# The third key tile of a four-layer cross-attention kernel: from two token halves packed side by side to one whole-array tile

## The chip, the cores and the metric

The kernel runs on all eight cores of one Trainium2 chip. Each core takes one of the eight batch elements and nothing passes between cores. The metric is the device time in microseconds (us) of the slowest core.

## What is computed

Four cross-attention layers follow one another; the residual `x` (112 tokens, 320 channels) passes through them, and each attends to the same context (375 tokens, 512 channels) with 20 heads of 16 channels:

```python
# every layer, in short
q = heads(x @ Wq);  k = heads(ctx @ Wk);  v = heads(ctx @ Wv)
out = merge(softmax(q k^T / 4) v) + small_part   # small_part: 4 or 8 extra tokens, own weights
x = out @ Wo + b + x
```

Layers 0 and 2 have two segments of context tokens with their own weights and their own softmax (77 text tokens, the others "ip" tokens: `L0_kip`, `L2_kip`). Layer 1 adds boxes and masks, layer 3 a norm of probabilities times context. Keys are computed in 320 channels x up to 375 tokens, which makes tiles of 128, 128 and 64 channels.

## The kernel before, in words

**Order.** A planner (`make_plan`) knows every step of the four layers with its engine, an assumed duration and what it waits for, and writes one fixed order for each engine. In the real run each engine takes its steps in that order and blocks at a step whose semaphores are not there yet; steps behind it wait as well. The planner charges SP 1.3 us for each packing step of key tile 1 and 1.3 * 2 us for each of tile 2. Since durations in the planner change, orders of engines may change too, also where no line of the step itself does.

**Pieces.** `piece` (L796 on) computes keys K(l, i), values V(l, c) and small parts into two PSUM banks that take turns. In layers 0 and 2 (`TWO`) a key tile is made in fp32: part 0 and part 1 are two context chunks each with the ip weights, all tokens from 77 on, and the 77 text tokens with `L0_k` or `L2_k` close it. A matmul in fp32 leaves two records in the trace. In layers 1 and 3 the weights are in `SPLIT`: ScalarE (ACT) rounds them to fp32r and GpSimd (POOL) keeps the rest, and a product is three fp32r matmuls for each of four chunks (L823), so 12 in all. Key tile 2 is the exception in every layer: it is made in fp32 straight from the loaded weights (L826 to L834), its 64 channels twice in the array, the first 188 tokens in columns 0 to 63 and the rest in columns 64 to 127.

```python
halves = [(w, t0, HALF, 0, t0), (w, HALF, m, 64, 0)]
...
last = mm(dst[p0:p0 + 64, d0:d0 + hi - lo], w[:, k, 256:C], ct[:, k, lo:hi],
          start=(k == 0), stop=(k == NCK - 1), tile_position=(0, p0))
```

**After a key tile.** ACT copies it to fp32r (`copy_piece`), VectorE (DVE) subtracts for the low part (`key_low`). In layer 0 ten `select_keys` steps on PE put keys into the packed form, two for each bank (u = 8 and 9 use tile 2, L928 to L936: four matmuls over 64 rows and 188 columns, with a wait of PE on itself, `k_half`, between the halves). In layers 1 to 3 SP does that with DMAs (`pack_keys`, L713 to L743): 6 for tile 1 (L739), 12 for tile 2 (L742; two for each of 3 row sets and 2 halves of heads), each set waiting for the copy or the low part. Heads 16 to 19 read what comes from tile 2.

**SP's queue after the packing of layer 1.** In order: 6 + 12 packing DMAs, `WO(1)` (output weights of layer 1, 800 KB in two DMAs, L718, waits for the output product y(0) of layer 0), `WQ(2)` (query weights, 480 KB, L757, waits for Q(1), the query product of layer 1, L891), then `L2_k` and `L2_kip` (640 KB each, two DMAs each, L707), `L2_v`, `L2_vip`. PE's order there: Q(1), rest of V(1), the small pieces, scores s(1,0) to s(1,7) (L953), b(1,0) (transposed scores, L1001), s(1,8), b(1,1), s(1,9), M(1,1) (L971), and then K(2,0), whose part 0 needs `L2_kip` (L839). Layer 3 has the same pattern, with `WO(2)` after y(1), `WQ(3)` after Q(2), then `L3_k`, whose rounding is a step of ACT.

Of the kernel before, what the change touches and what calls it, by code (L numbers as in the profile page):

```python
# [27 lines left out]
TXT = 77  # L28
# [8 lines left out]
NT = 3  # L37
GROUPS, GH = 5, 4
CHUNKS = GROUPS * NT
HALF = 188  # L40
# [73 lines left out]
def piece_parts(p):  # L114
    kind, l, i = p
    if kind == "K":
        return 3 if TWO[l] and i < 2 else 2
    return 2 if kind in ("V", "VT", "X", "G") else 1
# [13 lines left out]
def only_split(name):  # L132

    return name in SPLIT and not name.endswith("_k")
# [9 lines left out]
def split_piece(p):  # L144

    kind, l, i = p
    return kind == "G" or kind in ("K", "V", "VT") and piece_weights(p)[0] in SPLIT and not (kind == "K" and i == 2)
# [17 lines left out]
def even(n):  # L165
    return n + n % 2
# [99 lines left out]
def make_plan():  # L266
# [41 lines left out]
    def piece(p):  # L308
# [11 lines left out]
        for part in range(count):  # L320
            if kind == "K" and i == 2:
                us = us_pe(HALF, 2) + 0.1
            elif kind == "K" and TWO[l]:
# [30 lines left out]
        if kind == "K":  # L354
            wide = HALF if i == 2 else MAIN[l]
# [49 lines left out]
    def back(l):  # L405
# [12 lines left out]
        for u in range(PAIRS if l == 0 else 0):  # L418
            add("PE", "ks", l, u, us_half(TE, 2) + 0.05, [("kl", l, 1 if u < 8 else 2)] + (
# [89 lines left out]
def build(nc, ins, out_t):  # L509
    with ExitStack() as ctx:  # L510
# [21 lines left out]
        KC, KC2 = sb("k_parts", [128, 2, 2, TE], F32R), sb("k_parts2", [128, 2, HALF], F32R)  # L532
# [77 lines left out]
        select_zeros, select_step, k_half = sem("select_zeros"), sem("select_step"), sem("k_half")  # L610
# [42 lines left out]
        def key_tile(l, i):  # L653

            src = KVB[:, NTH["K", l, i] % 2, :]
            if i == 2:
                return src[:, 0:HALF], [KC2[:, n, :] for n in range(2)]
            return src[:, 0:TE], [KC[:, n, i, :] for n in range(2)]
# [38 lines left out]
        def _(sp):  # L697
# [22 lines left out]
            def pack_keys(l, n):  # L720
# [15 lines left out]
                for half in range(2):  # L736
                    rows = slice(HALF_AT * half + MROWS + r, HALF_AT * half + HROWS, len(KPARTS))
                    if i == 1:
                        sp.dma_start(KP[l % 2][rows, 0:8, :].bitcast(F32), KC[half:128:2, part, :, :].bitcast(F32)).then_inc(k_packed[0], 16)  # L739
# [37 lines left out]
        def _(pe):  # L777
# [6 lines left out]
            def piece(nth, part):  # L784
# [26 lines left out]
                if split_piece(p):  # L811
# [4 lines left out]
                    for k in chunks:  # L816
                        for n, (a, b) in enumerate(PARTS):
                            if kind == "K":
                                out, left, right = dst[:, 0:even(m)], WS[:, s % 2, a, k, 128 * i:128 * i + 128], CTS[:, b, k, 0:even(m)]
# [4 lines left out]
                elif kind == "K" and i == 2:  # L824
                    w = weight(key_weights(l)[0])
                    halves = [(w, t0, HALF, 0, t0), (w, HALF, m, 64, 0)]  # L826
                    for k in chunks:
                        for w, lo, hi, p0, d0 in halves:
                            last = mm(dst[p0:p0 + 64, d0:d0 + hi - lo], w[:, k, 256:C], ct[:, k, lo:hi],  # L829
                                      start=(k == 0), stop=(k == NCK - 1), tile_position=(0, p0))  # L830
                    if part == 1 and TWO[l]:
                        w = weight(key_weights(l)[1])
                        for k in range(NCK):
                            last = mm(dst[0:64, 0:TXT], w[:, k, 256:C], ct[:, k, 0:TXT],  # L834
                                      start=(k == 0), stop=(k == NCK - 1), tile_position=(0, 0))
                elif kind == "K" and part < 2:
                    w = weight(key_weights(l)[0])
                    for k in chunks:
                        last = mm(dst[:, t0:m], w[:, k, 128 * i:128 * i + 128], ct[:, k, t0:m],  # L839
                                  start=(k == 0), stop=(k == NCK - 1))  # L840
                elif kind == "K":
                    w = weight(key_weights(l)[1])
                    for k in range(NCK):
                        last = mm(dst[:, 0:TXT], w[:, k, 128 * i:128 * i + 128], ct[:, k, 0:TXT],  # L844
# [68 lines left out]
            def select_keys(u):  # L913
# [25 lines left out]
            def scores(l, h):  # L939
# [6 lines left out]
                elif h == 16:  # L946
                    pe.wait_ge(k_packed[1], 192 * l)
# [209 lines left out]
        def _(act):  # L1157
# [7 lines left out]
            def copy_piece(nth):  # L1165
# [3 lines left out]
                if kind == "K":  # L1169
                    if l:  # L1170
# [3 lines left out]
                        else:  # L1174
                            act.wait_ge(k_packed[i // 2], (192 if i == 2 else 96) * (l - 1))
# [382 lines left out]
        def _(pool):  # L1558
# [28 lines left out]
            for sel, n, p0 in ((SELK8, 8, 0), (SELK4, 4, 0), (SELK4, 4, 64)):  # L1587
                if p0:
                    pool.wait_ge(select_step, 1)
                last = select_matrix(g_, sel, KPARTS, n, p0)  # L1590
                if (n, p0) == (4, 0):
                    last.then_inc(select_step, 1)
# [173 lines left out]
```

## Time and profile before

| | us |
|---|---|
| median of 3 runs | 222.66 (222.11 to 222.88) |
| the profiled execution | 221.87 |
| its span on the slowest core (core 1) | 220.1 |
| spans of the eight cores | 208.3 to 220.1 |
| PE busy, of the span | 198.9 (90%) |
| DVE, ACT, POOL busy | 122.7, 107.3, 76.4 |
| mean granted TensorE clock, cores 1 and 3 | 0.933, 0.977 |

The profiled execution has 1.8 us around its span. Engines: PE is the matmul engine, PEld its weight loads, SPq the queue on which SP issues DMAs. "granted clock" is the share of TensorE's full 2.4 GHz that the chip gave: 0.50 is 1.2 GHz. In a row of a timeline or chain the first number is the start and the second the duration, both in us; square brackets hold the idle time of the engine before the row and what ended it.

### The profile page before, as it was taken

How to read it: one execution, taken by the hardware profiler on the slowest of the kernel's cores; microseconds unless marked ns; L12 is line 12 of the kernel's file. 1: busy time of each engine (PE TensorE's matmuls, PEld its weight loads, DVE VectorE, ACT ScalarE, POOL GpSimd, SP SyncE). 2: the span in 40 equal slices, each digit the busy share in tenths (PEclk: the TensorE clock that was granted, in tenths of full speed). 3: DMA queues.
4: the chain of work that ended last, by engine and by line, in shares of the span. 5: the costliest groups of instructions: out<-in, count | busy, mean ns of one | idle time of the engine just before them, and what ended most of it. 6: DMA issues, size and time to landing. Idle time of an engine off the chain costs nothing.

```text
span 220.1 us, 4734 instructions; the slowest of 8 cores (208.3 to 220.1 us)
## 1 busy us (share of the span) xinstructions
PE 198.9 (90%) x1738; PEld 166.5 (76%) x1738; DVE 122.7 (56%) x329; ACT 107.3 (49%) x259; POOL 76.4 (35%) x114
## 2 busy tenths in 40 slices
PE   7639999989999995899699997999999899999982
PEld 6338777569879963688589986888989788778871
DVE  6261426587956235159914157495424746599862
ACT  2001584487841176456510378676126885645430
POOL 9990041065760003236200008265000189852000
PEclk9857999999999999589859998899999999999997
DMA  6999577798045189500551692006750000000000
GB/s 159 266 275 310 195 159 262 207 239 273 5 107 139 34 241 283 192 3 0 118 98 36 172 306 109 3 3 135 113 166 0 0 3 0 4 1 3 0 0 26
DMA packets 12242, 25.56 MB, mean 116 GB/s; under 512 B 2320, under 2 KB 3772, under 8 KB 12220
## 3 DMA queue, kind: packets, MB, share of 16 engines
q1 hardware_dynamic: 12060, 25.24, 41.5%
q8 instruction: 14, 0.23, 0.4%
q0 software_dynamic: 160, 0.02, 0.1%
q14 instruction: 8, 0.07, 0.1%
HBM read 20.72 MB, written 0.14 MB: 95 GB/s over the span
## 4 chain that ended last, share of the span: by engine, by line
PE 64%; DMA 12%; DVE 12%; ACT 4%; issue 4%; SPq 2%; DVEq 0%; ACTq 0%
PE pieces L823 11%; DMA weights<-in_L_k 8%; PE scores_t L1001 6%; PE pieces L1096 6%; PE scores L953 5%; DMA weights<-in_L_kip 5%; PE pieces L850 4%; PE misc L891 4%; PE o_acc L1022 3%; PE pieces L839 3%; PE pieces L829 3%; PE scores L1044 3%; DVE neg_max L1388 2%; ACT q_packed L1159 2%; PE scores_t L1044 2%
## 5 line engine op out<-in xcount | busy, mean ns | idle before, releaser
L1388 DVE TENSOR_REDUCE neg_max<-scores 112x1 fp32r<-112x77 f32 (+2 forms) x120 | 43.1, 407 | 28.2 <-PE scores L953 27.4
L1250 ACT ACTIVATE probs<-scores_t 128x448 f32<-128x448 f32 (+3 forms) x60 | 31.6, 538 | 15.6 <-PE scores_t L1001 15.2
L1658 POOL TENSOR_TENSOR parts<-weights,parts 128x1280 fp32r<-128x1280 f32 x6 | 17.5, 2918 | 41.8 <-ACT parts L1159 41.8
L953 PE MATMUL scores<-k_packed,q_packed 114*112 114x368 f32 (+2 forms) x80 | 28.8, 393 | 2.0 <-DVE neg_max L1388 1.8
L1001 PE MATMUL scores_t<-q_packed,k_packed 114*128 114x224 f32 (+3 forms) x120 | 24.0, 299 | 1.0 <-ACT q_packed L1159 0.9
L1001 PEld LDWEIGHTS scores_t<-q_packed,k_packed 114*128 114x128 f32 (+3 forms) x120 | 19.3, 194 | 5.2 <-issue 3.8
L632 POOL TENSOR_TENSOR parts<-probs,parts 128x448 fp32r<-128x448 f32 (+1 forms) x12 | 13.8, 1162 | 22.7 <-ACT parts L1159 22.6
L1096 PE MATMUL pieces<-parts,gram 128*128 128x448 f32 (+2 forms) x90 | 21.3, 374 | 0.1
L823 PE MATMUL pieces<-parts,ctx_parts 128*128 128x320 f32 (+4 forms) x120 | 20.6, 317 | 0.0
L953 PEld LDWEIGHTS scores<-k_packed,q_packed 114*112 114x112 f32 x80 | 14.1, 183 | 7.7 <-issue 4.7
L839 PE MATMUL pieces<-ctx,weights 128*128 128x290 f32 (+1 forms) x32 | 13.6, 564 | 5.6 <-DMA weights<-in_L_kip 3.5
L823 PEld LDWEIGHTS pieces<-parts,ctx_parts 128*128 128x128 f32 (+4 forms) x120 | 17.5, 181 | 0.3 <-issue 0.3
L1096 PEld LDWEIGHTS pieces<-parts,gram 128*128 128x128 f32 (+2 forms) x90 | 15.5, 183 | 2.6 <-issue 0.7
L1159 ACT ACTIVATE q_packed<-scores_t 50x224 fp32r<-50x224 f32 x40 | 14.1, 352 | 4.5 <-PE scores_t L905 3.2
L1159 ACT ACTIVATE q_packed<-misc 2x224 fp32r<-2x224 f32 x40 | 13.9, 347 | 4.6 <-PE misc L971 3.6
L1022 PE MATMUL o_acc<-probs,v 128*21 128x112 f32 (+3 forms) x480 | 15.5, 262 | 0.3 <-ACT o_raw L1159 0.2
L839 PEld LDWEIGHTS pieces<-ctx,weights 128*128 128x128 f32 x32 | 7.5, 258 | 8.0 <-issue 7.0
L1502 DVE TENSOR_TENSOR weights<-pieces,probs 128x448 f32<-128x448 f32 (+1 forms) x15 | 9.2, 620 | 7.5 <-PE pieces L1096 4.8
L1022 PEld LDWEIGHTS o_acc<-probs,v 128*21 128x21 f32 (+3 forms) x480 | 11.5, 102 | 1.8 <-issue 0.8
L1159 ACT ACTIVATE k_parts<-pieces 128x376 fp32r<-128x376 f32 (+1 forms) x12 | 5.1, 427 | 15.7 <-PE pieces L844 11.5
L1159 ACT ACTIVATE v<-pieces 128x320 f32<-128x320 f32 (+5 forms) x13 | 5.2, 400 | 15.5 <-PE pieces L823 12.8
L1159 ACT ACTIVATE o_raw<-o_acc 128x224 f32<-128x224 f32 (+1 forms) x20 | 6.1, 305 | 13.0 <-PE o_acc L1022 13.0
(173 smaller groups left out, 376.8 us busy)
## 6 DMA issues: line engine op xcount, KB each, us to landing
k_packed<-k_parts SPq DMA_DIRECT2D x18, 188.0 KB, 4.1
weights<-in_L_k SPq DMA_DIRECT2D x8, 320.0 KB, 6.9
weights<-in_L_v SPq DMA_DIRECT2D x8, 320.0 KB, 7.7
weights<-in_S_k SPq DMA_DIRECT2D x8, 320.0 KB, 8.4
weights<-in_S_v SPq DMA_DIRECT2D x8, 320.0 KB, 6.7
wq<-in_L_q SPq DMA_DIRECT2D x4, 480.0 KB, 8.7
wo<-in_L_o SPq DMA_DIRECT2D x4, 480.0 KB, 4.9
ctx<-in_ctx SPq DMA_DIRECT2D x4, 375.0 KB, 8.8
```

Source lines behind the costliest of these rows:

```text
L632: e.tensor_tensor(PTS[0:r, g % 2, 1, i, :], PT[(GROUPS * 3 + g) % 3][0:r, i, :], PTS[0:r, g % 2, 0, i, :], ALU.subtract).then_inc(p_low[g ...
L823: last = mm(out, left, right, start=(k == 0 and n == 0), stop=(k == NCK - 1 and n == 2))
L839: last = mm(dst[:, t0:m], w[:, k, 128 * i:128 * i + 128], ct[:, k, t0:m], start=(k == 0), stop=(k == NCK - 1))
L953: mm(SB_[0:SQ, h % 2, 0:n], QP[0:XROWS, u, half, :], KP[l % 2][0:XROWS, u, 0:n], start=True, stop=True).then_inc(s_ready, 1)
L1001: last = mm(dst[:, t, :, :], KP[l % 2][0:XROWS, 2 * g + t, 128 * c:128 * c + r], QP[0:XROWS, 2 * g + t, :, :], start=True, stop=True)
L1022: last = mm(OT[32 * j:32 * j + VW, lo:lo + SQ], VA[l % 2][0:r, c, GH * g + j, :], PT[G % 3][0:r, c, j * SQ:(j + 1) * SQ], start=(c == 0), ...
L1044: last = mm(out_bank(l, t)[:, 0:SQ], wide(WOF, g, t), OTN[:, g, :], start=(g == 0), stop=(g == GROUPS - 1 and l < 3))
L1096: last = mm(KVB[0:r, k % 2, 0:GH * SQ], GM[0:rj, a, at:at + r], PTS[0:rj, g % 2, b, j, :], start=(j == 0 and n == 0), stop=(j == i and n = ...
L1159: return nc.scalar.activation(dst, src, ACT.Copy, scale=scale)
L1250: nc.scalar.activation(PT[G % 3][0:r, c, :], ST[0:r, n % 2, 0:GH * SQ], ACT.Exp, scale=SCALE).then_inc(exp_done, 1)
L1388: last = v.tensor_reduce(MX[:, h // GH, h % 2, h % GH // 2, s:s + 1], SB_[0:SQ, h % 2, t0:t1], AX.X, ALU.max, negate=True)
L1658: g_.tensor_tensor(WS[:, l % 2, 1, :, :], W[:, SLOT[SPLIT[l]], :, :], WS[:, l % 2, 0, :, :], ALU.subtract).then_inc(w_low, 1)
```

## The change

Key tile 2 becomes the last 128 channels (192 to 319, of which rows 64 to 127 are the wanted ones) with all tokens in one row, in the layout of tiles 0 and 1. So layers 1 and 3 make it with the split weights (12 fp32r matmuls of full width), and layers 0 and 2 with fp32 matmuls on the whole array in three parts. Layer 0's two last select steps become two matmuls each. SP's packing of tile 2 is 6 DMAs a layer, not 12, with twice the bytes each. The slots of `L1_k` and `L3_k` come free when the split is done, and the second use of a split buffer (`L2_v`) waits for K(1,2). The planner's figures follow.

```diff
-HALF = 188
 def piece_parts(p):
...
-        return 3 if TWO[l] and i < 2 else 2
+        return 3 if TWO[l] else 2
 def only_split(name):
-    return name in SPLIT and not name.endswith("_k")
+    return name in SPLIT
 def split_piece(p):
...
-    return kind == "G" or kind in ("K", "V", "VT") and piece_weights(p)[0] in SPLIT and not (kind == "K" and i == 2)
+    return kind == "G" or kind in ("K", "V", "VT") and piece_weights(p)[0] in SPLIT
...
-            if kind == "K" and i == 2:
-                us = us_pe(HALF, 2) + 0.1
-            elif kind == "K" and TWO[l]:
+            if kind == "K" and TWO[l]:
...
-                    add("SP", "kp", l, 3 * i + r, 1.3 * i, [made[KPARTS[r]], past("kcp", l - 1, PAIRS - 1),
-                                                            past("b", l - 2, CHUNKS - 1)], 0.5 * i, "kp")
+                    add("SP", "kp", l, 3 * i + r, 1.3, [made[KPARTS[r]], past("kcp", l - 1, PAIRS - 1),
+                                                            past("b", l - 2, CHUNKS - 1)], 0.5, "kp")
...
-        KC, KC2 = sb("k_parts", [128, 2, 2, TE], F32R), sb("k_parts2", [128, 2, HALF], F32R)
+        KC = sb("k_parts", [128, 2, NT, TE], F32R)
...
+        def key_channels(w, k, i):
+            at = (0, 128, C - 128)[i]
+            return w[:, k, at:at + 128]
...
                     else:
-                        for k in range(2):
-                            sp.dma_start(KP[l % 2][rows, 8:PAIRS, HALF * k:HALF * k + HALF].bitcast(F32),
-                                         KC2[64 * k + half:64 * k + 64:2, part, :].bitcast(F32)).then_inc(k_packed[1], 16)
+                        sp.dma_start(KP[l % 2][rows, 8:PAIRS, :].bitcast(F32),
+                                     KC[64 + half:128:2, part, 2, :].bitcast(F32)).then_inc(k_packed[1], 16)
...
-                elif kind == "K" and i == 2:
-                    w = weight(key_weights(l)[0])
-                    halves = [(w, t0, HALF, 0, t0), (w, HALF, m, 64, 0)]
...
                 elif kind == "K" and part < 2:
                     w = weight(key_weights(l)[0])
                     for k in chunks:
-                        last = mm(dst[:, t0:m], w[:, k, 128 * i:128 * i + 128], ct[:, k, t0:m],
+                        last = mm(dst[:, t0:m], key_channels(w, k, i), ct[:, k, t0:m],
                                   start=(k == 0), stop=(k == NCK - 1))
...
                 else:
-                    for k in range(2):
-                        if k:
-                            pe.wait_ge(k_half, u - 7)
-                        rows = slice(64 * k, 64 * k + 64)
-                        for part in range(2):
-                            last = mm(dst[:, HALF * k:HALF * k + HALF], SELK4[rows, part, t, :], KC2[rows, part, :],
-                                      start=(part == 0), stop=(part == 1))
-                        if k == 0:
-                            last.then_inc(k_half, 1)
+                    for part in range(2):
+                        last = mm(dst[:, 0:TE], SELK4[:, part, t, :], KC[:, part, 2, :], start=(part == 0), stop=(part == 1))
...
-                    pe.wait_ge(k_packed[1], 192 * l)
+                    pe.wait_ge(k_packed[1], 96 * l)
```

## Rows read from the trace of the kernel before

**Rows 1.** Cores: span and mean granted clock of cores 0, 1 and 3.

```profile
core 0: 215.2 us, clock 0.948
core 1: 220.1 us, clock 0.933
...
core 3: 208.3 us, clock 0.977
```

**Rows 2.** Timeline of PE, core 1, from the end of y(0) to K(2,0).

```profile
71.91 0.39 PE L1044 MATMUL scores_t<-o_heads,wo 128*128 128x112 f32 x2
...
73.94 2.16 PE L891 MATMUL misc<-xt,wq 128*128 128x112 f32 x18
...
83.75 0.59 PE L953 MATMUL scores<-k_packed,q_packed 114*112 114x368 f32 x2
...
88.84 2.32 PE L839 MATMUL pieces<-ctx,weights 128*128 128x298 f32 x4 [3.03 <-DMA weights<-in_L_kip]
```

**Rows 3.** Timeline of SP's queue, core 1, the packing of layer 1 and what follows.

```profile
67.30 8.08 SPq L742 DMA_DIRECT2D k_packed<-k_parts  x12
75.42 1.04 SPq L718 DMA_DIRECT2D wo<-in_L_o  x2
76.51 0.43 SPq L757 DMA_DIRECT2D wq<-in_L_q  x1
```

**Rows 4.** Windows, core 1: length, five engines' busy us (instructions), granted clock, DMA share, GB/s.

```profile
76.10:88.80 12.70, 9.54 (x76) 6.12 (x74) 5.58 (x11) 8.21 (x25) 2.06 (x5) 0.97 0.88 246
88.80:93.50 4.70, 4.66 (x13) 3.69 (x14) 0.99 (x2) 2.25 (x3) 1.59 (x1) 0.50 0.46 174
```

**Rows 5.** Timeline of PE: Q(1) and K(2,0) part 0 on core 0, K(2,0) part 0 on core 3.

```profile
72.93 2.16 PE L891 MATMUL misc<-xt,wq 128*128 128x112 f32 x18
...
86.71 2.18 PE L839 MATMUL pieces<-ctx,weights 128*128 128x298 f32 x4 [1.94 <-DMA weights<-in_L_kip]
...
83.69 1.23 PE L839 MATMUL pieces<-ctx,weights 128*128 128x298 f32 x4
```

**Rows 6.** Chain that ended last, core 1, layer 0: K(0,1) parts 1 and 2, K(0,2).

```profile
21.13 0.99 PE pieces L839 x4
22.12 0.85 PE pieces L844 x8
22.97 0.76 PE pieces L829 x7
...
24.12 0.59 PE pieces L829 x6
25.18 0.39 PE scores_t L905 x2
```

**Rows 7.** Chain that ended last, core 1: K(2,2), and what follows it.

```profile
108.82 1.45 PE pieces L829 x7
...
113.04 1.06 PE pieces L829 x6
...
115.00 0.87 PE o_acc L1022 x24
```

**Rows 8.** Chain that ended last, core 1: half of K(1,0), half of K(1,2).

```profile
51.52 1.02 PE pieces L823 x6
...
60.08 0.83 PE pieces L829 x8
```

**Rows 9.** Chain, core 1: two selects of tiles 0 and 1, one of tile 2.

```profile
30.71 0.69 PE scores_t L926 x4
...
39.99 0.38 PE scores_t L933 x2
40.41 0.44 PE scores_t L933 x2
```

**Rows 10.** Instructions on the key parts, core 1: ns min/median/max, first and last start.

```profile
L1159 ACT ACTIVATE k_parts<-pieces x12: 321/470/487, 16.5 to 151.8; 128x376 fp32r<-128x376 f32 x8, 128x188 fp32r<-128x188 f32 x4
```

**Rows 11.** Timeline of ACT, core 1: the rounding of the layer-3 key weights.

```profile
131.74 1.27 ACT L1159 ACTIVATE parts<-weights 128x1280 fp32r<-128x1280 f32 x1 [0.45 <-DMA weights<-in_L_k]
```

More of the change, by code:

```diff
@@ L354, in piece @@
         if kind == "K":
-            wide = HALF if i == 2 else MAIN[l]
+            wide = MAIN[l]
             add("ACT", "kc", nth, 0, us_act(wide), [done, past("kl", l - 1, i), past("kp", l - 1, 3 * i + 2 if i else 5),
@@ L418, in back @@
         for u in range(PAIRS if l == 0 else 0):
-            add("PE", "ks", l, u, us_half(TE, 2) + 0.05, [("kl", l, 1 if u < 8 else 2)] + (
+            add("PE", "ks", l, u, us_half(TE, 2), [("kl", l, 1 if u < 8 else 2)] + (
                 [("kcp", l, u - 2)] if u > 1 else [("qc", l, GROUPS - 1 - u), ("qd", l, GROUPS - 1 - u)]))
@@ L609, in build @@
         k_selected, k_copied = sem("k_selected"), [sem("k_copied_dve"), sem("k_copied_act")]
-        select_zeros, select_step, k_half = sem("select_zeros"), sem("select_step"), sem("k_half")
+        select_zeros, select_step = sem("select_zeros"), sem("select_step")
         q_select_ready, k_select_ready = sem("q_select_ready"), sem("k_select_ready")
@@ L653, in key_tile @@
         def key_tile(l, i):
[L655 to L658, printed above, removed]
+            return KVB[:, NTH["K", l, i] % 2, 0:TE], [KC[:, n, i, :] for n in range(2)]
+        def key_channels(w, k, i):
+            at = (0, 128, C - 128)[i]
+            return w[:, k, at:at + 128]
         def flat(t):
@@ L738, in pack_keys @@
                     if i == 1:
-                        sp.dma_start(KP[l % 2][rows, 0:8, :].bitcast(F32), KC[half:128:2, part, :, :].bitcast(F32)).then_inc(k_packed[0], 16)
+                        sp.dma_start(KP[l % 2][rows, 0:8, :].bitcast(F32), KC[half:128:2, part, 0:2, :].bitcast(F32)).then_inc(k_packed[0], 16)
                     else:
-                        for k in range(2):
-                            sp.dma_start(KP[l % 2][rows, 8:PAIRS, HALF * k:HALF * k + HALF].bitcast(F32),
-                                         KC2[64 * k + half:64 * k + 64:2, part, :].bitcast(F32)).then_inc(k_packed[1], 16)
+                        sp.dma_start(KP[l % 2][rows, 8:PAIRS, :].bitcast(F32),
+                                     KC[64 + half:128:2, part, 2, :].bitcast(F32)).then_inc(k_packed[1], 16)
             for kind, l, n in ORDER["SP"]:
@@ L818, in piece @@
                             if kind == "K":
-                                out, left, right = dst[:, 0:even(m)], WS[:, s % 2, a, k, 128 * i:128 * i + 128], CTS[:, b, k, 0:even(m)]
+                                out, left, right = dst[:, 0:even(m)], key_channels(WS[:, s % 2, a, :, :], k, i), CTS[:, b, k, 0:even(m)]
                             else:
@@ L823, in piece @@
                             last = mm(out, left, right, start=(k == 0 and n == 0), stop=(k == NCK - 1 and n == 2))
-                elif kind == "K" and i == 2:
-                    w = weight(key_weights(l)[0])
-                    halves = [(w, t0, HALF, 0, t0), (w, HALF, m, 64, 0)]
[L827 to L835, printed above, removed]
                 elif kind == "K" and part < 2:
@@ L843, in piece @@
                     for k in range(NCK):
-                        last = mm(dst[:, 0:TXT], w[:, k, 128 * i:128 * i + 128], ct[:, k, 0:TXT],
+                        last = mm(dst[:, 0:TXT], key_channels(w, k, i), ct[:, k, 0:TXT],
                                   start=(k == 0), stop=(k == NCK - 1))
@@ L1174, in copy_piece @@
                         else:
-                            act.wait_ge(k_packed[i // 2], (192 if i == 2 else 96) * (l - 1))
+                            act.wait_ge(k_packed[i // 2], 96 * (l - 1))
                     full, parts = key_tile(l, i)
@@ L1586, in _ @@
             pool.wait_ge(select_zeros, 2)
[L1587 to L1592, printed above, removed]
+            select_matrix(g_, SELK8, KPARTS, 8, 0).then_inc(select_step, 1)
+            pool.wait_ge(select_step, 1)
+            last = select_matrix(g_, SELK4, KPARTS, 4, 64)
             last.then_inc(k_select_ready, 1)
```

## Prediction, made before the change ran

> **What bounds the kernel now.** I read the spans of the cores first, then the chain that ended last, then the timelines of PE and of SP's queue around the longest wait of PE behind the start, and the windows there. The cores run the same program and end up to 11.8 us apart, the slow ones with the lower clock [rows 1]. PE is busy 90% of core 1's span, so nearly all that PE does lies on the path. One long gap remains: PE stands 3.03 us ahead of K(2,0), until `L2_kip` lands at 88.84 [rows 2], and after it the granted clock is 0.50 for a window of 4.66 busy us [rows 4], half of them lost: 2.33 us. On core 0 the same gap is 1.94 us and the first part still runs in 2.18 us; on core 3 there is no gap and it takes 1.23 us [rows 5].
>
> The load is late because of what is ahead of it on SP's queue. Twelve packing DMAs of key tile 2 hold SP from 67.30 to 75.38; only then goes `WO(1)` [rows 3], though y(0), for which it waits, ended at 72.30 [rows 2]. `WQ(2)` follows at 76.51 [rows 3], just after Q(1) ended at 76.10 [rows 2]. From 76.10 to 88.80 the DMAs move 246 GB/s with a busy share of 0.88 [rows 4]: this stretch is bound by bytes.
>
> **What the change removes on SP.** Six DMAs a layer go. Their pitch in layer 1 is 8.08 / 12 = 0.67 us [rows 3], so packing would end at 67.30 + 4.0 = 71.3 if a DMA with twice the bytes takes as long to issue, and at 75.4 as now if it takes twice as long. I take 71.3, since those of the same row must only be named in longer runs; the end at 75.4 is the third rival. `WO(1)` then waits for y(0), not for the packing: 72.8 with the 0.5 us of PE work below. `WQ(2)` cannot move: Q(1) ends at 76.10 + 0.5 = 76.6. What is gained is that 800 KB (128 partitions x 1600 floats) are out of the way. At 246 GB/s those are 3.3 us, so `L2_kip` could land at 88.8 - 3.3 + 0.1 = 85.6. The other end: `WO(1)`, `WQ(2)`, `L2_k` and `L2_kip` are 2.62 MB or 10.7 us; counted back from 88.8, data flow from 78.1, which is 2.7 us behind the issue of `WO(1)`. With `WQ(2)` first at 76.65, flow starts at 79.3, and 1.80 MB take 7.3 us: 86.6. I take 86.6, 2.2 us earlier than now, as the more careful of two near ends. In layers 2 and 3 the fewer DMAs buy little: `WO(2)` and `WQ(3)` wait for y(1) and Q(2), and the loads behind them cannot go sooner; what is packed from tile 2 is read only by heads 16 to 19. The slot of `L1_k` comes free earlier, but `L2_k` stands behind `WQ(2)` anyway, and the rounding of `L2_v`, which now waits for K(1,2) as well, waits longer for its load.
>
> **What that does to PE.** If K(2,0) stays where it is in PE's order, PE comes to it at 88.84 - 3.03 + 0.5 = 86.3 and waits 0.3 us. But the order is the planner's, and it now charges SP 1.3 us a packing step of tile 2, not 2.6. By its account the load lands sooner, so K(2,0) may be put ahead of b(1,0) to M(1,1), right behind s(1,7), which ended at 84.34 [rows 2]; PE would come to it at 84.8 and wait 1.8 us, and 1.5 us of work (84.34 to 85.81) would stand behind the load, not ahead of it. I take a wait of 1.3 us, three quarters of the way: 1.7 us less waiting, with 1.1 us of work put behind. What a microsecond of this wait is worth: at the least (3.03 + 2.33) / 3.03 = 1.8 us, from its own window alone [rows 2, 4]. At the most by the other cores: core 0 spends 215.2 - 75.1 = 140.1 us behind Q(1), core 1 220.1 - 76.1 = 144.0 [rows 1, 2, 5], 3.9 us more for 1.09 us more wait, 3.6 for one. I take 3.0, nearer to the end that has the whole span in it. So -5.2 + 1.1 = -4.1 us, between -2.0 and -7.0 or, if the order stays, up to -9.
>
> **What the new key tiles cost PE.** Layer 0: K(0,2) took 0.76 and then 1.06 us (24.12 to 25.18); K(0,1), which the new one copies, takes 0.99 for a part and 0.85 for the text [rows 6], so 2 x 0.99 + 0.85 = 2.83, +1.0 us. A select step of tile 2 took 0.38 + 0.44 us and of the other tiles 0.69 / 2 [rows 9]: twice -0.48, -1.0 us. Layer 0 comes out at +0.1. K(1,2) took 0.83 a half; in fp32r parts a half is 1.02 [rows 8]: +0.4 us, ahead of Q(1), which makes the 0.5 us used above. K(3,2): +0.4 us more. K(2,2) took 1.45 + 1.96 (113.04 to 115.00) [rows 7], mostly at the lower clock. At full clock the new one is 2.83: -0.6 against these rows. At half clock it is two parts of 2.32 [rows 2] and a text part of at most 1.7: +2.9. I take the +1.0 of layer 0, as both layers make the same matmuls. Nothing covers these terms, as PE has no gap in those stretches.
>
> The rows show that the packed halves of K(0,2) ran 0.76 us where the same columns on the whole array ran 0.99 [rows 6]. The Trainium skill (TensorEngine Tiling (Array Packing), Overview) lets two tiles with an output of at most 64 channels go up to twice as fast, which speaks against this change. By that rule an unpacked K(2,2) would cost +1.8 us and not +1.0; the row is nearer to a fifth or a quarter, and the sum goes by it.
>
> **ACT and DVE.** Four copies grow from 321 to some 470 ns [rows 10] and DVE's subtractions alike; cost nothing, as PE's other matmuls run beside them and the next user of the bank comes two pieces later. If that cover is gone, it is 0.15 us a layer on each. ACT's rounding of the layer-3 key weights already waits 0.45 us for its load [rows 11]; if the planner sets that step earlier too, the copies behind it (maxima into the queries) wait, and PE's b(2,0) with them. Between 0 and one such rounding, 1.27 us; I take 0.3, as that load itself does not move.
>
> **Sum.** -4.1 + 0.1 + 0.4 + 1.0 + 0.4 + 0.3 = -1.9 us. The profiled execution took 221.87 (span 220.1 and 1.8 around), 0.8 under the median; the same difference on the median 222.66 gives 220.8 us.
>
> **Rivals.** 1. The wait goes altogether: K(2,0) stays in place or the load lands at 85.6. Core 3, without a gap and 11.8 us shorter, speaks for it; against it, one core that still waits sets the time, and gaps differ from core to core. 2.7 us of wait less at 3.0 is -8.2, with the 2.2 us of tile costs -6.0: 216.7 us. Chance 0.25.
> 2. Slower: the load gains nothing, as all cores load at once and share what 246 GB/s now is. It decides where the flow behind `WQ(2)` falls under 1.80 MB in 88.8 - 79.3 us, 190 GB/s. For it: DMA share is already 0.88 [rows 4]. Against: 0.82 MB leave the same stretch, and the queue is nearly empty before. Then the 2.2 us of tiles stay, and the work put behind the load, up to 1.1, partly on top: +2.3, 225.0 us. Chance 0.23.
> 3. The change does not shorten SP: 6 DMAs of twice the bytes hold it as long as 12. `WO(1)` still goes at 75.4 and only the wait's cover grows, by the 0.5 us that PE comes later; the tile costs behind it, 1.7 us, remain: 224.0 us. Against it: the twelve carry few bytes each, so issuing and not moving sets their pitch. Chance 0.07.
>
> **How the numbers follow.** The forecast, that part of the wait goes and the tiles eat over half of it, has 0.45, with its own range of 219.0 to 222.4 from the value of a microsecond (1.8 or 3.6) and the ends of K(2,2). A measurement can tell 0.3% or 0.7 us from no change. Of the 0.45, 0.31 lie below 222.0 and 0.14 within. With 0.25 for rival 1, faster has 0.56; same 0.15, with 0.01 of rival 3; slower 0.29 from rivals 2 and 3. The range runs from 216.6, just past rival 1, to 224.6, short of the end of rival 2.
>
> **What would show it.** Right: six L742 DMAs in layer 1 that end near 71.3 on core 1, `WO(1)` within 0.5 us behind y(0), `L2_kip` landing near 10 us behind the end of Q(1) and not 12.7; PE's gap ahead of K(2,0) 0.3 to 1.8 us; K(2,2) near 2.8 us at full clock; a select of tile 2 near 0.35 us. Wrong: `L2_kip` as late behind Q(1) as before; the gap as long; half clock behind K(2,0) on the slowest core as now; or a new wait, ACT on the layer-3 key weights for over 1 us.

## The result, and the profile after

The changed kernel takes 213.44 us (median of six runs, 210.53 to 217.12) against 222.77 for the kernel before beside it: a ratio of 0.9557, 95% interval 0.9467 to 0.9647, 4.4% faster. The forecast was 220.8, and the range ended at 216.6. A second set of six gave 213.99 (213.20 to 214.52). Some executions are slowed on a few cores by a lower clock; ratios leave these executions out, and as the profiled execution of the first set is one of them (217.12), its core 1 is read below, which was not slowed, and the second set's profile for the largest span.

Spans, from the cores view of the changed kernel; they answer to [rows 1]:

```profile
core 0: 215.3 us, clock 0.958
core 1: 209.7 us, clock 0.958
...
core 3: 208.0 us, clock 0.984
```

The timeline of PE on core 1, Q(1), K(2,0) parts 0 and 1, Q(2) (L877 is the L891 of before, L825 its L839); it answers to [rows 2]:

```profile
72.20 2.16 PE L877 MATMUL misc<-xt,wq 128*128 128x112 f32 x18
...
85.51 1.48 PE L825 MATMUL pieces<-ctx,weights 128*128 128x298 f32 x4 [1.46 <-DMA weights<-in_L_kip]
...
88.20 1.97 PE L825 MATMUL pieces<-ctx,weights 128*128 128x298 f32 x4
...
112.45 2.16 PE L877 MATMUL misc<-xt,wq 128*128 128x112 f32 x18
```

The timeline of SP's queue on core 1, which answers to [rows 3]:

```profile
64.93 3.68 SPq L740 DMA_DIRECT2D k_packed<-k_parts  x6
70.56 0.83 SPq L717 DMA_DIRECT2D wo<-in_L_o  x2
74.39 0.33 SPq L755 DMA_DIRECT2D wq<-in_L_q  x1
74.76 2.18 SPq L706 DMA_DIRECT2D weights<-in_L_k  x2
```

And two windows of core 1, to the landing of `L2_kip` and behind it, which answer to [rows 4]:

```profile
74.36:85.51 11.15, 9.53 (x76) 6.13 (x75) 5.58 (x11) 8.21 (x25) 2.06 (x5) 1.00 0.80 235
85.51:90.20 4.69, 4.69 (x16) 3.72 (x17) 0.99 (x2) 2.47 (x4) 1.12 (x1) 0.64 0.32 112
```

The six packing DMAs take 3.68 us where twelve took 8.08, `WO(1)` follows y(0), and the wait ahead of K(2,0) is 1.46 us where it was 3.03. That much was forecast. The window behind the wait has a granted clock of 0.64, not 0.50; on three other cores the first part of K(2,0) still takes 2.31 to 2.33 us, as it did before. But the difference in time is larger than this can carry. From the start of Q(1) to the start of Q(2) core 1 now takes 40.25 us (112.45 - 72.20); before it took 48.13 (Q(2) started at 122.07 there). Over the eight cores this stage was 40.2 to 49.6 us (mean 45.5) and is 37.0 to 40.8 (39.0), while Q(2) to Q(3) stays at 39.0 and 39.2 in the mean and Q(3) to the end at 58.2 to 60.2.

Not all of that is time saved in the stage. Two parts of the values of layer 2, V(2), stand right ahead of Q(2) in the kernel before and right behind it in the changed one. PE on core 1, first before:

```profile
120.25 1.98 PE L823 MATMUL pieces<-parts,ctx_parts 128*77 128x320 f32 x12
122.07 2.15 PE L891 MATMUL misc<-xt,wq 128*128 128x112 f32 x18
```

and after (Q(2) is the row at 112.45 above):

```profile
114.37 1.97 PE L821 MATMUL pieces<-parts,ctx_parts 128*77 128x320 f32 x12
```

From row to row they are 1.8 us. The planner's new order moved them; the next stage now has them, and is hardly longer for it.

What else the load does not explain stands in the chain that ended last of the kernel before, 10 us behind the load; the prediction read past it. The rows are start, us, what:

```profile
99.01 0.85 DVE sums L1405
99.87 2.78 DVE small_scores L1454
102.65 0.02 issue
102.67 0.33 DVE small_max L1447
```

Beside it, the timelines of POOL, DVE and PE on the same core of the kernel before:

```profile
99.54 2.91 POOL L1658 TENSOR_TENSOR parts<-weights,parts 128x1280 fp32r<-128x1280 f32 x1 [1.66 <-ACT parts L1159]
...
99.78 2.85 DVE L1454 TENSOR_TENSOR small_scores<-small_scores,box_mask 112x160 f32<-112x160 f32 x1
...
106.69 0.33 PE L971 MATMUL misc<-ident_r,neg_max 112*66 112x112 f32 x2 [1.56 <-DVE neg_max L1388]
```

DVE's addition of the box mask, on 112x160 elements, takes 2.85 us while POOL subtracts the low part of `L2_vip`, and ends 0.2 us behind that (102.63 and 102.45). PE, which needs DVE's maxima (queued behind), stands 1.56 us. The same rows of the changed kernel:

```profile
89.08 5.81 POOL L1634 TENSOR_TENSOR parts<-weights,parts 128x1280 fp32r<-128x1280 f32 x2 [4.62 <-ACT parts L1138]
...
96.04 0.37 DVE L1433 TENSOR_TENSOR small_scores<-small_scores,box_mask 112x160 f32<-112x160 f32 x1
```

The planner's new order puts ACT's rounding of `L2_vip` behind e(1,3) and not e(1,6), so POOL has both subtractions done by 94.89, and the addition takes 0.37 us (2.85 on all eight cores before, 0.37 to 0.68 now). The Trainium skill (SBUF — State Buffer, Who interferes with whom) describes such a block: a DVE instruction with two inputs in SBUF and a GpSimd instruction that reads SBUF share a pair of ports, and the one that starts first keeps it for its whole length. The traces agree where POOL starts first: in the kernel before the addition ends 0.2 us behind POOL's subtraction on every core. That POOL waits where DVE starts first no run here shows clearly.

### The profile page after: what moved, and what is told of

The parts are those of the page before. It is cut to its first block, busy times and chain, and to the rows that moved or that the text cites. A ratio compares the mean times of both kernels' runs of the same rounds, so it can differ in the third digit from the quotient of the medians.

```text
span 215.3 us, 4653 instructions; the slowest of 8 cores (202.8 to 215.3 us)
## 1 busy us (share of the span) xinstructions
PE 200.1 (93%) x1710; PEld 169.4 (79%) x1710; DVE 121.4 (56%) x329; ACT 107.5 (50%) x259; POOL 75.2 (35%) x108
## 3 DMA queue, kind: packets, MB, share of 16 engines
q1 hardware_dynamic: 11196, 25.24, 42.1%
## 4 chain that ended last, share of the span: by engine, by line
PE 72%; DMA 8%; DVE 8%; ACT 4%; issue 3%; SPq 2%; DVEq 0%; ACTq 0%
PE pieces L821 14%; PE pieces L825 7%; PE scores_t L980 6%; PE pieces L1075 6%; PE scores L932 6%; DMA weights<-in_L_k 5%; PE o_acc L1001 4%; PE pieces L836 4%; DMA weights<-in_L_kip 4%; PE misc L877 4%; PE scores L1023 3%; PE pieces L830 3%; PE scores_t L1023 2%; ACT q_packed L1138 2%; SPq L706 1%
## 5 line engine op out<-in xcount | busy, mean ns | idle before, releaser
L1229 ACT ACTIVATE probs<-scores_t 128x448 f32<-128x448 f32 (+3 forms) x60 | 31.0, 538 | 14.3 <-PE scores_t L980 13.8
L932 PE MATMUL scores<-k_packed,q_packed 114*112 114x368 f32 (+2 forms) x80 | 28.0, 385 | 1.4 <-DVE neg_max L1367 1.2
L980 PE MATMUL scores_t<-q_packed,k_packed 114*128 114x224 f32 (+3 forms) x120 | 23.2, 297 | 2.0 <-ACT q_packed L1138 1.7
L1075 PE MATMUL pieces<-parts,gram 128*128 128x448 f32 (+2 forms) x90 | 22.6, 390 | 0.1
L825 PE MATMUL pieces<-ctx,weights 128*128 128x290 f32 (+1 forms) x48 | 19.8, 557 | 2.3 <-issue 1.5
L1075 PEld LDWEIGHTS pieces<-parts,gram 128*128 128x128 f32 (+2 forms) x90 | 16.5, 195 | 2.7 <-issue 0.5
L825 PEld LDWEIGHTS pieces<-ctx,weights 128*128 128x128 f32 x48 | 11.5, 260 | 6.4 <-issue 4.1
L821 PE MATMUL pieces<-ctx_parts,parts 128*128 128x368 f32 (+1 forms) x72 | 15.4, 352 | 0.4 <-DVE k_parts L1346 0.4
L1138 ACT ACTIVATE k_parts<-pieces 128x376 fp32r<-128x376 f32 x12 | 5.8, 481 | 18.8 <-PE pieces L830 18.1
L821 PEld LDWEIGHTS pieces<-ctx_parts,parts 128*128 128x128 f32 x72 | 12.7, 200 | 0.8 <-issue 0.6
```

The source lines that it names most:

```text
L821: last = mm(out, left, right, start=(k == 0 and n == 0), stop=(k == NCK - 1 and n == 2))
L825: last = mm(dst[:, t0:m], key_channels(w, k, i), ct[:, k, t0:m], start=(k == 0), stop=(k == NCK - 1))
L932: mm(SB_[0:SQ, h % 2, 0:n], QP[0:XROWS, u, half, :], KP[l % 2][0:XROWS, u, 0:n], start=True, stop=True).then_inc(s_ready, 1)
L980: last = mm(dst[:, t, :, :], KP[l % 2][0:XROWS, 2 * g + t, 128 * c:128 * c + r], QP[0:XROWS, 2 * g + t, :, :], start=True, stop=True)
L1075: last = mm(KVB[0:r, k % 2, 0:GH * SQ], GM[0:rj, a, at:at + r], PTS[0:rj, g % 2, b, j, :], start=(j == 0 and n == 0), stop=(j == i and n = ...
L1138: return nc.scalar.activation(dst, src, ACT.Copy, scale=scale)
```

## The experiments

The load of `L2_kip` (load theory), DVE held beside POOL (order theory) and the key tiles themselves (tile theory) are told apart by giving one kernel the order or the code of the other. "Stage" is the time from the start of Q(1) to that of Q(2), over the eight cores; "next stage" that from Q(2) to Q(3). In the old order the two parts of V(2), 1.8 us, lie in the stage and in the new order in the next, so a stage in the one order is compared with one in the other only with that in mind. Each kernel ran six times (the first of them eight) beside the kernel before. Chips and sets differ, so that the new kernel itself has a ratio of 0.9557 in one set and 0.9726 in the other; small differences are read within a set. In the diffs, `move` takes a step out of an engine's order and puts it ahead of another.

**Code and order apart.** First: all of the new code, with the five orders of the kernel before written out.

```diff
-ORDER = make_plan()
+ORDER = {
...
+}
```

(Part 2 of K(0,2) and of K(2,2), which the old order lacks, stands behind part 1.)

> The new code with every engine's steps in the order of before; the third part of K(0,2) and K(2,2) stands right behind the second. Load theory (the gain is the L2_kip load landing sooner, and the clock that no longer falls behind the gap): the packing is 6 DMAs, WO(1) goes at y(0), so the gap ahead of K(2,0) is under 1 us on most cores and the time is 213 to 215 us. Order theory (a part of the gain is that the new order rounds L2_vip earlier, so that POOL's subtraction no longer stands beside DVE's addition of the box mask, 2.85 us long before and 0.37 to 0.68 after): that addition takes 2.8 us again and the time is 216 to 219 us.

Measured: 218.06 us (215.67 to 218.98), ratio 0.9845 (0.9773 to 0.9916). The wait ahead of K(2,0) is 0 to 1.03 us, K(2,0) runs at full clock on every core (1.23 to 1.24 us), the addition takes 2.84 to 2.86, the stage 40.3 to 41.9. So the new code, without any new order, does all to that wait that was hoped for, and brings 1.6%, not 4.4.

The other half: the code of before in the order of the new kernel, written out in the same way, without those two parts.

> The code of before with the steps in the new order (without the third parts of K(0,2) and K(2,2), which it does not have). Load theory: 12 packing DMAs keep WO(1) back, the gap ahead of K(2,0) stays near 2 to 3 us and the time stays at 220 to 223 us. Order theory: the addition of the box mask takes under 0.7 us, and the time falls to 217 to 220 us although the load is late.

Measured: 218.16 us (217.76 to 219.62), 0.9847 (0.9778 to 0.9916). The wait is 0.9 to 3.44 us (mean 2.2, 2.0 in the kernel before), the addition 0.37 to 0.68, the stage 38.0 to 42.1; but the next stage is 43.2 to 45.8, as ACT waits 1.4 to 3.5 us for `L3_k`.

Third: the new kernel with its packing of tile 2 cut into twelve DMAs again.

```diff
-                        sp.dma_start(KP[l % 2][rows, 8:PAIRS, :].bitcast(F32),
-                                     KC[64 + half:128:2, part, 2, :].bitcast(F32)).then_inc(k_packed[1], 16)
+                        for cols in (slice(0, 188), slice(188, TE)):
+                            sp.dma_start(KP[l % 2][rows, 8:PAIRS, cols].bitcast(F32),
+                                         KC[64 + half:128:2, part, 2, cols].bitcast(F32)).then_inc(k_packed[1], 16)
...
```

> The new kernel with the packing of tile 2 again in 12 DMAs of half the columns; order and tiles are the new ones. Load theory: WO(1) goes some 3 us later, the gap ahead of K(2,0) grows to 2 to 3 us with half clock behind it, and the time goes back to 218 to 221 us. Order theory: less than half of the gain is lost, 214 to 217 us.

Measured: 218.91 us (218.06 to 220.50), 0.9882 (0.9809 to 0.9955). The sum is where the load theory had it, the place is not: the wait ahead of K(2,0) is 0 to 1.99 us and the stage 38.0 to 40.7, nearly as in the new kernel. Twelve DMAs do not bring the wait of before back: its mean is 0.8 us here, 0.5 and 0.6 in the two profiles of the new kernel, and 2.2 in the run before this, which has the same order and as many DMAs but the old tiles. By SP's and PE's timelines the packing ends 1.6 to 2.3 us ahead of the end of Q(1) here and 0.1 to 1.7 there. That PE, with more to do for the new tiles ahead of Q(1), gives this cover is likely, but not shown apart. The loss is in the next stage (43.2 to 44.2). SP's timeline on core 1 of this run shows why:

```profile
109.51 0.82 SPq L717 DMA_DIRECT2D wo<-in_L_o  x2
110.89 6.08 SPq L741 DMA_DIRECT2D k_packed<-k_parts  x8
117.02 0.56 SPq L756 DMA_DIRECT2D wq<-in_L_q  x1
117.63 0.90 SPq L706 DMA_DIRECT2D weights<-in_L_k  x2
```

The new order has two packing steps between `WO(2)` and `WQ(3)`. With eight DMAs they hold SP for 6.08 us (four take 2.45 in the new kernel), and `L3_k` goes late: ACT waits 1.8 to 3.6 us for it. So the prediction's "In layers 2 and 3 the fewer DMAs buy little" does not hold in the new order.

**DVE beside POOL.** The two steps of `L2_vip` put back late in the new kernel:

```diff
 ORDER = make_plan()
+move("ACT", ("wh", 3, 0), ("e", 1, 7))
+move("POOL", ("wl", 3, 0), ("nq", 1, 0))
```

> The new kernel with two steps moved back: ACT's rounding of L2_vip behind e(1,6) and POOL's subtraction for it behind the spread of the small keys, as before. Load theory: no change, 213 to 214 us. Order theory: the addition of the box mask takes 2.8 us again and the time rises by 2 to 3 us, to 215.5 to 217 us.

Measured: 216.05 us (214.68 to 218.08), 0.9724 (0.9639 to 0.9809); the stage 39.0 to 41.8, in the mean 1.3 and 1.9 us more than in the two profiles of the new kernel. On the chip of its second set it is 2.1 us slower, and no run of the one reaches into those of the other; the ratios, 0.9724 and 0.9726, do not show it. The addition takes 0.31 us, which the order theory had not expected. The timelines of POOL, DVE and PE on core 3 tell what happened:

```profile
95.11 2.96 POOL L1643 TENSOR_TENSOR parts<-weights,parts 128x1280 fp32r<-128x1280 f32 x1 [1.51 <-ACT parts L1147]
...
95.00 0.31 DVE L1442 TENSOR_TENSOR small_scores<-small_scores,box_mask 112x160 f32<-112x160 f32 x1
95.34 0.32 DVE L1435 TENSOR_REDUCE small_max<-small_scores 112x20 f32<-112x160 f32 x1
95.70 2.56 DVE L1436 TENSOR_TENSOR small_exp<-small_scores,small_max 112x160 f32<-112x160 f32 x1
...
100.25 0.33 PE L959 MATMUL misc<-ident_r,neg_max 112*66 112x112 f32 x2 [0.97 <-DVE neg_max L1376]
```

The addition began 0.11 us ahead of POOL's subtraction and got through; the reduction with one input ran beside it in its 0.32 us; the next instruction with two inputs took 2.56 us, against 0.33, and ended 0.2 us behind POOL's. The theory holds, with the victim one instruction later.

The reverse, in the kernel before:

```diff
 ORDER = make_plan()
+move("ACT", ("wh", 3, 0), ("md", 1, 2))
+move("POOL", ("wl", 3, 0), ("kb", 3, 0))
```

> The kernel before with two steps moved ahead: ACT's rounding of L2_vip right behind e(1,3), POOL's subtraction for it ahead of the spread of the small keys. Load theory: nothing changes, 222 to 224 us. Order theory: the addition of the box mask takes under 0.7 us and the time falls by 2 to 3 us, to 219.5 to 221.5 us, unless ACT, which now waits for L2_vip ahead of e(1,4), gives it back.

Measured: 218.25 us (217.27 to 219.94), 0.9844 (0.9764 to 0.9924). The addition takes 0.26 us, the stage 38.2 to 44.3 (mean 42.3 for 45.5). Two moved steps in the old kernel bring as much as all the new code in the old order (ratios 0.9844 and 0.9845). This run also prices the wait for the load alone: without one the stage is 38.24 us (core 1), with 1.04 to 1.61 us of it 41.1 to 41.7, with 2.65 to 3.22 us 43.7 to 44.0: 1.7 to 3.1 us for one (one core, with 0.86 us of wait and 44.29, lies outside).

**The load alone, in the kernel before.**

```diff
 ORDER = make_plan()
+move("SP", ("WO", 1, 0), ("kp", 1, 8))
```

and, in a kernel of its own,

```diff
 ORDER = make_plan()
+move("SP", ("W", 2, "L2_kip"), ("kp", 1, 3))
+move("SP", ("W", 2, "L2_k"), ("kp", 1, 6))
```

> The kernel before with WO(1) ahead of the last four packing DMAs of layer 1; nothing else moves, and WQ(2), L2_k and L2_kip are issued when they were. If the load is late because the 800 KB of WO(1) stand right ahead of it, L2_kip lands 2 to 3 us sooner behind Q(1), the gap ahead of K(2,0) falls to about 1 us and the time to 219 to 221 us. If the issue of the load itself sets its landing, or the sharing of memory between the cores, the gap stays at 2 to 3 us and the time at 222 to 224 us.

> The kernel before with L2_kip issued ahead of the packing of layer 1 and L2_k behind its first six DMAs; packing stays at 18 DMAs and the DVE stall stays. This prices the gap ahead of K(2,0) with the clock behind it by itself. Load theory: no gap, full clock there, and 3 to 5 us less than before, 218 to 220 us. Order theory: about half of the new kernel's gain is out of reach, as the box mask still takes 2.8 us, so not under 217 us.

Measured: 218.71 us (216.36 to 220.04), 0.9837 (0.9768 to 0.9907), wait 0 to 1.17 us; and 218.79 (217.15 to 221.19), 0.9845 (0.9771 to 0.9919), no wait on any core. In the second the stage is 40.4 to 40.6 us on four cores, 41.2 on one and 43.6 to 44.9 on three. What sets these three apart is the clock behind the other delay, here in two windows on core 7 (217.2 us), before and behind PE's 1.56 us for DVE:

```profile
96.00:101.00 5.00, 3.93 (x45) 3.17 (x43) 4.83 (x12) 2.84 (x8) 2.13 (x3) 1.00 0.00 0
101.49:109.49 8.00, 8.00 (x58) 6.10 (x60) 3.50 (x8) 2.83 (x7) 0.84 (x2) 0.50 0.74 149
```

PE is busy through all of the second window at a granted clock of 0.50, the lower level of 1.2 GHz. In the eight microseconds behind the same delay the clock is 0.57 and 0.60 on the two other slow cores, 0.79 on core 5 and 1.00 on core 3.

**Both delays.** In the kernel before both moves together; and in the new code with the old order the last two lines alone:

```diff
 ORDER = make_plan()
+move("SP", ("W", 2, "L2_kip"), ("kp", 1, 3))
+move("SP", ("W", 2, "L2_k"), ("kp", 1, 6))
+move("ACT", ("wh", 3, 0), ("md", 1, 2))
+move("POOL", ("wl", 3, 0), ("kb", 3, 0))
```

> The kernel before with its tile code, with both delays taken away in its orders: L2_kip and L2_k issued ahead of the packing of layer 1, and ACT's rounding and POOL's subtraction of L2_vip moved to where the new kernel has them. Two-delay theory (the gap ahead of K(2,0) and DVE's addition held while POOL subtracts are two separate delays of one stage, and each costs that stage some 3 to 4 us, clock included): Q(1) to Q(2) near 38 us on all cores, the addition under 0.7 us, no gap ahead of K(2,0) and no idle of 1.56 us of PE for DVE behind it; 213 to 216 us. Overlap theory (the one delay hides in the other, so that the second brings nothing): Q(1) to Q(2) 40 us or more, 217 to 219 us. Tile theory (the new key tiles themselves gain the rest): as overlap, 217 to 219.

> The new key tiles in the order of the kernel before (one wait less at K(2,0), 218.1 us so far), with only the two steps of L2_vip moved earlier as in the new kernel. Two-delay theory: Q(1) to Q(2) 37 to 39 us, 213 to 216 us, the same as the new kernel within 1%, so that these two steps are all that the new order is worth. Rival (the rest of the new order matters: text parts of K(2,2) behind y(1), WO(2) and the packing of layer 2 in another order): 216 us or more, near the 218 without the move.

> The new kernel unchanged, on the same chip as the three others, as their scale: 212 to 215 us by every theory.

Measured on one chip: 214.81 us (214.25 to 215.51), 0.9771 (0.9690 to 0.9852); 215.36 (214.49 to 217.66), 0.9807 (0.9698 to 0.9916); the new kernel 213.99 (213.20 to 214.52), 0.9726 (0.9654 to 0.9797). With no new tile at all the old kernel comes to 0.4% of the new one, its stage 38.2 to 39.4. They are two delays, and they add: with the old tiles in the old order the stage is 45.5 us in the mean over the cores of one profile, 42.3 with the two steps early, 41.9 with the loads ahead and 38.5 with both, so the load is worth 3.6 or 3.8 us and the stall 3.2 or 3.4, whichever goes first. What this kernel still lacks is in the next stage, where five cores wait 1.5 to 2.8 us for `L3_k`. The second expectation missed its stage: 39.7 to 42.5 us, not 37 to 39. It is in the old order, so 1.8 us of this are the two parts of V(2). Its PE timeline on core 5, the fastest, without a wait for the load:

```profile
89.62 0.75 PE L977 MATMUL misc<-small_k_heads,q_full 128*112 128x64 f32 x6 [0.79 <-ACT q_packed L1153]
...
99.53 0.48 PE L995 MATMUL scores_t<-q_packed,k_packed 114*128 114x224 f32 x2 [0.49 <-ACT q_packed L1153]
```

Ahead of the first wait ACT's rounding (87.35 to 88.62) stands before its copies for the queries, ahead of the second its copy of a key tile (98.25 to 98.73), and PE waits for the copies. Beside the run of this code without the two moves the stage is only 0.5 us shorter in the mean (40.75 for 41.24): there the 1.56 us of idle PE left the clock at 1.00 for the next eight microseconds on six of the eight cores, so the stall cost less. The rival is right in part: the rest of the new order counts.

**All loads ahead.** In the new kernel, twice:

```diff
 ORDER = make_plan()
+for name in ("L2_k", "L2_kip"):
+    move("SP", ("W", 2, name), ("kp", 1, 3))
+for name in ("L3_k", "L3_v"):
+    move("SP", ("W", 3, name), ("kp", 2, 3))
```

> The new kernel with L2_k and L2_kip issued ahead of the packing of layer 1, and L3_k and L3_v ahead of the packing of layer 2. Load theory: what gap is left ahead of K(2,0) (0 to 1.5 us in the new kernel) and the wait of ACT for L3_k go, and with them the half clock behind the gap: 209.5 to 212 us. If the DMAs that now run beside the packing hold up the packed keys, scores of layer 1 start later and nothing is gained: 213 to 215 us.

> The new kernel with the loads of layers 2 and 3 ahead of the packing, once more, beside the new kernel itself. Load theory: the new kernel still loses to late loads (gaps up to 1.5 us ahead of K(2,0), ACT's waits of 0.5 to 2.7 us), so this one is faster by 0.5 to 1.5%: 210 to 212 us. Rival (those waits are off the path): within 0.3% of the new kernel.

Measured: 211.74 us (209.95 to 215.44), 0.9530 (0.9464 to 0.9596), and, beside the 213.99 above, 211.69 (209.89 to 213.03), 0.9616 (0.9500 to 0.9731): 1.1% under the new kernel, and no run of the one reaches into those of the other. The waits for loads are gone but for 0.4 us of ACT on two cores, the stage is 36.95 us on most cores, the next 38.15 to 38.26 on all. The rival falls.

**What the new tiles are worth.** Three kernels: the code of before in its own order, with the moves below and the two of `L2_vip`; the code of before in the new order, with the moves below; and the new kernel with the loads ahead once more.

```diff
+move("SP", ("W", 2, "L2_kip"), ("kp", 1, 3))
+move("SP", ("W", 2, "L2_k"), ("kp", 1, 6))
+for name in ("L3_k", "L3_v"):
+    move("SP", ("W", 3, name), ("kp", 2, 3))
```

> The kernel before with its tile code; L2_kip and L2_k ahead of the packing of layer 1, L3_k and L3_v ahead of that of layer 2, and the two steps of L2_vip early. Cost theory (the new tiles cost PE the predicted 0.4 us a layer in K(1,2) and K(3,2) and 1.0 in K(2,2), and gain nothing but time on SP): Q(1) to Q(2) 38.2 as in the run without the loads of layer 3, Q(2) to Q(3) 37.7 on all cores; 210.5 to 212.5 us, level with or under the new kernel with its loads ahead. Gain theory (the new tiles bring something of their own): 213 us or more.

> The tile code of before in the new kernel's order with the loads of layers 2 and 3 ahead of the packing: only the tile code stands between this and the run beside it. Cost theory: Q(1) to Q(2) 36.0 to 36.6 against 36.95, Q(2) to Q(3) 37.7 against 38.15; 210 to 211.5 us, 0 to 0.8% faster than the new tiles. Gain theory: the twelve packing DMAs, or the shorter key tile, put a new wait somewhere (heads 16 to 19 late, as their packing now ends behind the loads), 212.5 us or more.

> The new kernel with the loads of layers 2 and 3 ahead of the packing, as the scale of the other two on this chip: 211 to 212.5 us by every theory; Q(1) to Q(2) 36.95, Q(2) to Q(3) 38.15.

Measured on one chip: 214.53 us (212.16 to 216.28), 0.9559 (0.9488 to 0.9630); **210.22** (208.62 to 210.71), 0.9396 (0.9344 to 0.9447); 211.47 (210.04 to 213.84), 0.9489 (0.9423 to 0.9555). The second, with the old tiles, is the fastest of the study: on this chip 1.0% under the third by the ratios (0.6% by the medians; the intervals overlap a little), and 210.22 us against 213.44 and 213.99 for the new kernel in two other sets. Stage and next stage without loss are 36.26 and 37.9 us with the old tiles, 36.95 and 38.15 with the new. The timeline of PE shows K(2,2), first of the second kernel (core 4):

```profile
100.74 0.85 PE L846 MATMUL pieces<-ctx,weights 128*64 128x111 f32 x8
...
105.32 0.70 PE L846 MATMUL pieces<-ctx,weights 128*64 128x111 f32 x7
...
105.88 0.56 PE L851 MATMUL pieces<-ctx,weights 128*64 128x77 f32 x6
```

and of the third (core 4):

```profile
103.01 1.18 PE L836 MATMUL pieces<-ctx,weights 128*128 128x298 f32 x4
...
107.82 1.18 PE L836 MATMUL pieces<-ctx,weights 128*128 128x298 f32 x4
...
109.50 1.03 PE L841 MATMUL pieces<-ctx,weights 128*128 128x77 f32 x8
```

The new tile costs, and the cost theory holds in its stages: +0.69 and +0.25 us. The first kernel missed its time by 2 us. Its stage is as expected, 38.2 to 38.8 us (with the 1.8 us of V(2) in it), but four cores stand at 38.8 to 39.2 in the next, not at 37.7. PE waits there three times for DVE's maxima (0.42, 0.28 and 0.16 us on core 4), and behind these waits the granted clock is 0.50 for some 3 us (124.1 to 127.3 on core 4). In the second kernel, where the two parts of V(2) stand ahead of these scores, one such wait of 0.18 us is left and the clock stays at 1.00 on every core. The profiled execution (212.16) is the fastest of the six; what else lengthened the others no trace shows.

## Why the prediction was wrong

The direction was right and the time was not: 213.44 us lies 3.2 under the low end. Its steps in order:

- **SP.** Right: six DMAs in 3.68 us (4.0 taken). `WO(1)` goes right behind y(0), `WQ(2)` with the end of Q(1). The third rival falls. But with twelve DMAs in the new kernel the wait grows only from 0.5 or 0.6 to 0.8 us in the mean over the cores, where the kernel before had 2.0: most of what the wait lost does not hang on their number.
- **The load.** It was to land 10.0 us behind Q(1)'s end (76.6 to 86.6), 2.7 sooner than before so counted; it lands 11.15 behind it (74.36 to 85.51), 1.6 sooner. The second rival falls.
- **K(2,0) earlier in PE's order.** Did not happen: PE comes to it 9.7 us behind Q(1)'s end, as before. The 1.1 us put behind the load fall away. The two misses cancel, which is luck, and so the wait of 1.46 us stands beside the forecast 1.3.
- **3.0 us for one of wait.** About its range (1.8 to 3.6): the run with the two steps moved early gives 1.7 to 3.1, and for waits over 3 us the lower end. So the load's term was too large: by the working below it brought core 1 some 2.1 us, not 4.1, though the wait came out as forecast.
- **Tile costs.** K(2,2) and K(3,2) were to cost 1.0 and 0.4 us; the runs with either tile in the new order give 0.69 for the stage of the one and 0.25 for that of the other. By PE's rows, from the start of each to that of the next, K(2,2) itself takes 1.85 us with the old tile and 2.95 with the new, 1.1 more where 1.0 was forecast; the rows beside it are 0.4 us shorter. By the rule weighed there, of the Trainium skill (TensorEngine Tiling (Array Packing), Overview), K(2,2) would have cost 1.8; a part made in two token halves took 0.85 us where the whole array takes 1.18. ACT's copies take 484 ns in the median (470 taken). For layer 0 and K(1,2) +0.5 was taken: Q(1) ends at 71.4 to 76.1 us on the cores, before at 74.1 to 77.2, in the mean 0.4 us earlier and not later, in too wide a spread to see the term.
- **ACT on `L3_k`.** 0.53 us on core 1 for 0.45 before. The mishap named there is real, but it belongs to the mixed kernels: 1.4 to 3.6 us where the new order meets twelve DMAs.
- **What failed: the sum has no term for any other step that the planner moves.** It said that the order is the planner's and then let it move K(2,0) and, for 0.3 us, ACT's rounding of `L3_k`. The order moved the two steps of `L2_vip`, and the stall that they caused was in the chain that the prediction had read, 2.78 us on the path, with 1.56 us of idle PE behind. It also moved the two parts of V(2) to where PE had been waiting for DVE's maxima. K(2,2) was even read there "mostly at the lower clock" [rows 7], without asking what the clock had fallen for: that stretch follows the 1.56 us.

How the stage of core 1 may be split is an estimate, pieced together from single cores of several runs; each figure starts where the last ends, so that they close on 7.9 us whatever their sizes. Before: 48.13 us. In the kernel before with the two steps early, a core with a wait of 3.02 us has 43.67: the stall, clock included, 4.5 us. Without any wait for the load it has 38.24: the load 5.4, of which the new kernel, 3.3 us over its own 36.95 without loss, gave back 2.1. The rest of the order is 38.24 - 36.26 = 2.0 and the tiles cost 0.7. That is -4.5 - 2.1 - 2.0 + 0.7 = -7.9. The means over the eight cores, 3.2 or 3.4 us for the stall and 3.6 or 3.8 for the whole load, do not hang on the choice of cores. Of the 2.0 us for the rest of the order, 1.8 are the two parts of V(2), which are now done in the next stage. That stage without loss is 37.7 us in the old order and 37.9 in the new (old tiles, loads ahead), so over both stages the rest of the order still gains 1.8 us.

The forecast had -4.1 for the load and +1.0 for the tile in this stage, -3.1. The time moved by 9.3 us, more than this core's stage, since it is the slowest core's: the largest span fell from 220.1 us, on cores that had lost most to the clock, to 211.9 us in the second set's profile.

That the first rival's 216.7 us is nearer does not bear it out. A wait is left on five and six of the cores in the two profiles. And without its tile costs that rival is 222.66 - 8.2 = 214.5 us; the kernel before with no such wait on any core took 218.79.

Shown is that the load, the stall and the rest of the order each bring time, and that the tiles cost some. The rest of the order is shown as a whole only. In the stage, beside the moved parts, PE's waits for ACT fall by some 0.6 us (0.39 and 0.50 us for copies of the queries on core 1 with the old order and no other wait, 0.33 for probabilities in the new order), and PE's other rows take 0.4 us more; in the next stage PE's waits for DVE's maxima fall from 0.86 to 0.18 us, and on some cores a stretch at half clock behind them goes. That the moved parts of V(2) fill these waits is read from the traces, and no run moves them alone. Open too is why the same 1.56 us of idle PE is followed by eight microseconds at half clock on some cores, by a shorter loss on others and by none on a third group.

## What to carry to other kernels

Where a planner writes the orders, a change of one assumed duration can change every queue: compare the two orders, step by step, ahead of any sum, or give the sum a term for it with bounds. Read the chain to its end: an instruction of DVE that takes nine times what its neighbours of the same shape take is a wait, whatever the view calls it, and the POOL row beside it here named the cause. To learn what a change is worth, run its code in the old order and the old code in the new order: here the tiles cost 0.9 us in two of the layers, and the loads and the orders brought all of the gain that the stages show. And look which steps lie between two marks before comparing the time between them: an order can carry work across a mark.

## What was not expected of the hardware

An instruction of DVE with two inputs in SBUF took 2.85 us beside a subtraction of POOL and ended 0.2 us behind it. It took 0.26 us where it began ahead of POOL's next instruction. In the new kernel it took 0.37 or 0.65 to 0.70 us, each time ending 0.2 us behind a shorter POOL instruction of 0.42 us, so that even there part of it is a wait. One with one input took its usual 0.32 beside the subtraction, and one that began 0.11 us before it was not held (0.31). And 1.56 us of idle PE in a stretch of small matmuls was followed, in the run with the loads ahead in the kernel before, by eight busy microseconds at a granted clock of 0.50 on core 7, at 0.79 on its core 5 and at 1.00 on its core 3.
